# The tree layer on sorted tokens: where registers are read, in what order chunks and biases are computed, and who scales the cells

## The chip, the cores and the metric

One core of a Trainium2 chip runs the kernel. The metric is the device time of one execution in microseconds (us), the median over several runs; lower is better. The engines work side by side and wait for each other through semaphores: TensorE (PE, matmuls and transposes; its weight loads are shown as PEld), VectorE (DVE), ScalarE (ACT), GpSimd (POOL) and SyncE (SP, which issues DMAs). Every engine has a sequencer that takes its instructions in order. In the profile a q behind an engine's name (PEldq, ACTq, DVEq) is work of that sequencer, such as reading a register from memory.

## The reference, cut to what matters

The whole program is a small vision transformer: 64 images, 8 tokens each, so 512 tokens (T) of 64 features (D), and four blocks of attention and feed-forward. The change concerns the feed-forward of the third block, a decision tree with 255 nodes in 8 levels:

```python
def _L2_ffn_ref(x, w1s, b1s, w2s, b2s):
    flat_x = x.reshape(B * S, D)
    current = jnp.zeros((T,), dtype=jnp.int32)
    for _ in range(DEPTH + 1):                      # DEPTH = 7
        all_nodes.append(current)
        score = jnp.einsum('td,td->t', flat_x, w1s[current]) + b1s[current]
        all_logits.append(score)
        choice = ((jnp.sign(score) + 1.0) / 2.0).astype(jnp.int32)
        current = current * 2 + choice + 1
    path_weights = jax.nn.gelu(jnp.abs(logits), approximate=False)
    for i in range(DEPTH + 1):
        t_i = jnp.einsum('td,tdo->to', flat_x, w2s[all_nodes[i]]) + b2s[all_nodes[i]]
        out = out + t_i * path_weights[:, i][:, None]
```

Each token takes one path from the root to a leaf. Its output is the sum over the path's nodes of its features times the node's 64x64 matrix plus the node's bias, scaled by the node's path weight.

## The kernel before, in words

The kernel is written by hand: each engine's list of instructions is a function (`@block.scalar`, `@block.vector`, `@block.tensor`), the order in it is the order of execution, and `wait_ge` and `then_inc` on semaphores tie the engines together. No planner is involved. `nth("name")` is the wait for a named step, `evac` (L503 to L505) is ScalarE's wait, copy and increment, `link` (L781) makes VectorE wait for its own last result, `table_for` (L514) makes ScalarE load a function table early, and `stay_busy(b, n)` (L1334 to L1338) lets TensorE run n matmuls of 128x512 bf16 on constants, which nobody reads ("fillers").

*Sorting.* After layer norm the tokens are sorted by the subtree of level 2 that they belong to (4 groups). TensorE computes the scores of the top three nodes (L1727), then ranks (L1733) behind fillers, VectorE makes permutation matrices `perm` (L1131), TensorE multiplies the tokens by them into `sorted_t` (L1742), and turns the permutations for the way back (`turn_places`, L1748, copied by ScalarE to `turned`). The sorted tokens lie in four blocks of 128 (Q = 4). A group may begin or end within a block, so at most seven pairs of a block and a group (PAIRS = 7) hold all tokens. VectorE computes which (L1137 to L1146) into `pairs`: seven block numbers and seven group numbers, times 4. Engines read them from memory into registers with `value_load`: ScalarE at L702, TensorE at L1765, VectorE at L1232 (both lists).

*Paths.* TensorE computes all scores (L1755), ScalarE takes their absolute value and GELU into `pathw`, VectorE derives the one-hot path `onehot` level by level (L1166) and masks `pathw` with it in two halves (L1169). `reduce_sum` over parts of it (L1174, L1182) gives the weights `upath` of nine chunks.

*Rounds.* A chunk k (CHUNKS = 9) is two nodes of each group's subtree of a level. Per chunk VectorE multiplies the tokens by the two weights (`spread_token`, L1190) into `zbuf`, TensorE transposes the four blocks (`transpose_z`, L1773) into bank k % 2, ScalarE copies (`copy_blocks`, L710) the block of each of the seven pairs to `z_t`, and TensorE multiplies each pair by its group's four subtree matrices at level 4 (`pair`, L1788, 128 rows by 256 columns, two passes), summing all chunks in banks 4 to 7. Chunk 0 is the two top levels and runs without pairs (L1804) into banks 2 and 3; 16 instructions of VectorE (`picks`, L1207 and L1209) take from it each token's group into `yacc`. The order on TensorE is: seven register loads, 20 fillers, transposes 0 and 1, chunk 0, chunks 1 and 2, transposes of `pathw` (L1815), chunks 3 and 4, root and bias products (L1823, L1825), chunk 5, then 21 pairs of chunks 6, 7 and 8 interleaved so that banks 4 to 7 finish one after another (`tree_done`). VectorE adds root and bias (L1219, L1222) before it spreads chunks 6 to 8.

*Cells.* A cell is one pair's output: 128 tokens by four subtrees by 64. VectorE prepares the rope tables (L1229, L1230), reads 14 registers (L1232), and for two cells at a time multiplies by the tokens' masks out of `onehot` (L1239), sums over the four subtrees (L1242) and adds the result to the block of `yacc` (L1246). `unsort(b)` (L1833 to L1838) multiplies block b of `yacc` by `turned`; it waits until b + 4 cells are added. VectorE then adds the residual (L1249), and the next block begins: TensorE transposes expert weights (L1867, L1874), runs 13 fillers and waits for `f7_ready`, the normalized features (L817), transposing them at L1882.

Of the kernel before, what the change touches and what calls it, by code (L numbers as in the profile page):

```python
# [80 lines left out]
def vit_tower(nc, a, rope_dram, rel_dram, out):  # L81
    ctx = ExitStack()
    with ctx:
# [19 lines left out]
                           "sorted_tr", "turned2_mm", "turned3_mm", "pathw_tr0", "pathw_tr1", "tree_b2", "unsorted"),  # L103
            "sort_by_act": ("sorted_ready", "turned0", "turned1", "xso_ready", "tree_abs0", "tree_abs1", "tree_gelu0",
                            "tree_gelu1", "turned2", "turned3", "pathw_t0", "pathw_t1"),
            "sort_by_dve": ("x6_parts", "groups_ready", "groups_moved", "perm0", "perm1", "perm2", "perm3",
                            "pairs_ready", "tree_choice0", "tree_choice1", "pathw_ready0", "pathw_ready1",
                            "tree_picked"),
# [46 lines left out]
        turned, _, picked = views(region_a[:, 6 * T:14 * T], (Q, T), (3 * T,), (2, 4 * D))  # L155
# [18 lines left out]
        _, pathw_t = views(region_b, (12, T), (2, T))  # L174
# [53 lines left out]
        steps = sb("steps", [1, 64])  # L228
        pairs = sb("pairs", [1, 2 * PAIRS], mybir.dt.int32)
# [12 lines left out]
        FIRST_CHUNK = {7: 1, 6: 5, 5: 7}  # L242
# [39 lines left out]
        def by_pos1(ap):  # L282
            return ap.rearrange("p c (g j) -> p c g j", j=SEQ)

# [217 lines left out]
        def _(act):  # L502
# [185 lines left out]
            for b in range(2):  # L688
                evac(turned[:, b, :], bank[5 + b][:, :], f"turned{b}_mm", 1, f"turned{b}")
# [8 lines left out]
            for b in range(2, Q):  # L698
                evac(turned[:, b, :], bank[(None, None, 7, 4)[b]][:, :], f"turned{b}_mm", 1, f"turned{b}")
            table_for(ACT.Sqrt)  # L700
            act.wait_ge(*nth("pairs_ready"))
            block_of = [act.value_load(pairs[0:1, i:i + 1], min_val=0, max_val=Q - 1) for i in range(PAIRS)]  # L702

            def copy_blocks(k):

                if k >= 3:
                    act.wait_ge(sem("tree_main"), k - 2)
                act.wait_ge(sem("z_tr"), k + 1)
                for i in range(PAIRS):
                    last = act.activation(z_t[:, k % 3, i * P:(i + 1) * P], bank[k % 2][:, ds(block_of[i] * P, P)],  # L710
                                          ACT.Copy)
                last.then_inc(sem("z_t_ready"), 1)

            evac(z_t[:, 0, 0:T], bank[0][:, :], "z_tr", 1, "z_t_ready")
            for k in range(1, 4):
                copy_blocks(k)
# [61 lines left out]
        def _(dve):  # L778
# [389 lines left out]
            for half, nodes in enumerate((slice(PARENTS, NODES), slice(0, PARENTS))):  # L1168
                dve.tensor_tensor(pathw[:, :, nodes], pathw[:, :, nodes], onehot[:, :, nodes], ALU.mult)\  # L1169
                    .then_inc(sem(f"pathw_ready{half}"), 1)  # L1170

            def node_weights(lv):
                n0, n = 2 ** lv - 1, 2 ** (lv - 5)
                return dve.reduce_sum(upath[:, :, FIRST_CHUNK[lv]:FIRST_CHUNK[lv] + n, :]  # L1174
                                      .rearrange("p q c s -> p q (c s)"),
                                      pathw[:, :, n0:2 * n0 + 1].rearrange("p q (t l) -> p q l t", t=16), axis=X)

            dve.wait_ge(*nth("pathw_ready1"))
            for k, lv in ((0, 2), (CHUNKS - 1, 4)):
# [3 lines left out]
                if k == 0:  # L1183
                    link(last)

                    def spread_token(k):

                        if k >= 2:
                            dve.wait_ge(sem("z_tr"), k - 1)
                        dve.tensor_tensor(zbuf[:, k % 2, :, :, :], bc(xso[:, :, 0:D], 2, 2), bc(upath[:, :, k, :], 3, D),  # L1190
                                          ALU.mult).then_inc(sem("z_ready"), 1)

                    spread_token(0)
                    link(node_weights(7))
                    spread_token(1)
# [18 lines left out]
            spread_token(4)  # L1214
            spread_token(5)
            dve.wait_ge(*nth("tree_picked"))
            dve.wait_ge(*nth("tree_b2"))
            for q in range(Q):
                last = dve.scalar_tensor_tensor(out=yacc[:, q, :], in0=tiles(2)[:, q, :], scalar=pathw[:, q, 0:1],  # L1219
                                                in1=yacc[:, q, :], op0=ALU.mult, op1=ALU.add)  # L1220
            link(last)
            link(dve.tensor_tensor(yacc[:, :, :], yacc[:, :, :], tiles(3), ALU.add))  # L1222
            spread_token(6)
            spread_token(7)
            spread_token(8)

            dve.wait_ge(sem("rope_in"), W["rope_in"])
            for n in range(2):
# [3 lines left out]
            block_of, subs_of = ([dve.value_load(pairs[0:1, n + i:n + i + 1], min_val=0, max_val=most)  # L1232
                                  for i in range(PAIRS)] for n, most in ((0, Q - 1), (PAIRS, 4 * (GROUPS - 1))))
            for b in range(4):
                mine = range(2 * b, min(2 * b + 2, PAIRS))
                dve.wait_ge(sem("tree_done"), b + 1)
# [777 lines left out]
```

## Time and profile before

| what | us |
|---|---|
| median of 3 runs | 276.69 |
| lowest, highest of them | 275.40, 277.52 |
| the profiled execution, its own time | 275.93 |
| its span, first to last instruction | 274.2 |
| TensorE busy, VectorE busy, ScalarE busy | 244.0, 135.7, 119.5 |
| the tree on sorted tokens, from sorted_t to the last unsorting matmul | 136.7 to 199.8 |

The times in the rows below are microseconds from the start of the span. An engine can be busy in the profile with fillers, so TensorE's 244.0 us say little of how much work it has. "Idle before" names who released the engine from its last wait; "issue" there means that nothing which the profile shows was waited for. The mean granted clock of TensorE over the whole span is 0.941 of 2.4 GHz; the clock has two levels, 1.2 and 2.4 GHz.

### The profile page before, as it was taken

What the parts mean: (1) busy time and instruction counts of PE and PEld (TensorE: products, weight loads), DVE (VectorE), ACT (ScalarE), POOL (GpSimd) and SP (SyncE); (2) the same over time, 40 slices, a digit from 0 to 9 for tenths busy, and PEclk for the clock granted to TensorE, in tenths of its full rate; (3) what the DMA queues carried; (4) which work ended last, traced back from release to release, by engine and by line L of the source; (5) the groups of instructions that cost most, each with busy time, mean ns of one, the idle gap of its engine ahead of it and who ended that gap; (6) DMA issues with size and microseconds to landing.
All of it is one profiled execution on the core that took longest, in us unless ns stands there. A gap on an engine that the chain in (4) does not pass through costs nothing.

```text
span 274.2 us, 4133 instructions
## 1 busy us (share of the span) xinstructions
PE 244.0 (89%) x1494; PEld 148.0 (54%) x1494; DVE 135.7 (50%) x417; ACT 119.5 (44%) x266; POOL 22.2 (8%) x46
## 2 busy tenths in 40 slices
PE   5898989989999999888959999795799989899995
PEld 1563556436953344665435887683764645643322
DVE  6235738498062553636567600806550556364542
ACT  4256455456649854553073440310054223529410
POOL 8202200000000010300000000000000000004100
PEclk9999997999999999979998999599658999999998
DMA  7925039999900000004000000000000000000000
GB/s 144 197 53 141 14 95 223 161 157 155 135 2 0 0 4 0 0 2 164 2 0 1 1 2 0 0 2 0 0 0 0 4 0 0 4 0 0 2 0 19
DMA packets 31564, 11.55 MB, mean 42 GB/s; under 512 B 29777, under 2 KB 30968, under 8 KB 31416
## 3 DMA queue, kind: packets, MB, share of 16 engines
q1 hardware_dynamic: 31192, 10.81, 24.1%
q10 hardware_dynamic: 352, 0.48, 0.7%
q8 instruction: 12, 0.20, 0.3%
q14 instruction: 8, 0.07, 0.1%
HBM read 11.09 MB, written 0.13 MB: 41 GB/s over the span
## 4 chain that ended last, share of the span: by engine, by line
PE 62%; DVE 20%; issue 5%; ACT 4%; DMA 3%; DVEq 3%; SPq 1%; POOL 0%; ACTq 0%
PE bank L1338 9%; PE bank L1788 4%; DMA region_a<-in_x_dram 3%; PE bank L1937 3%; PE bank L1939 3%; PE bank L1596 3%; DVE comp L938 3%; DVEq L1232 3%; PE bank L1571 2%; PE bank L1837 2%; PE bank L1693 2%; DVE wide L970 2%; SPq L325 1%; PE bank L1702 1%; PE bank L1517 1%
## 5 line engine op out<-in xcount | busy, mean ns | idle before, releaser
L1338 PE MATMUL bank<-other_b,ident_b 128*128 128x512 bf16 x242 | 64.9, 415 | 7.3 <-POOL other_b L444 3.3
L1338 PEld LDWEIGHTS bank<-other_b,ident_b 128*128 128x128 bf16 x242 | 24.2, 106 | 38.5 <-issue 14.1
L505 ACT ACTIVATE region_b<-bank 128x512 f32<-128x512 f32 (+3 forms) x38 | 20.3, 562 | 28.5 <-PE bank L1773 4.5
L517 ACT ACT_TABLE_LOAD x21 | 26.9, 1283 | 1.8 <-PEq L2002 1.4
L1788 PE MATMUL bank<-w2s,region_b 128*128 x98 | 23.6, 391 | 0.0
L1788 PEld LDWEIGHTS bank<-w2s,region_b 128*128 128x128 f32 x98 | 19.0, 199 | 2.5
L468 POOL TENSOR_TENSOR xc<-mv,h 128x256 f32<-128x256 f32 x8 | 4.9, 617 | 171.2 <-DVE var L806 96.8
L710 ACT ACTIVATE region_b<-bank 128x128 f32 x56 | 10.3, 312 | 17.6 <-PE bank L1773 17.6
L505 ACT ACTIVATE region_a<-bank 128x512 f32<-128x512 f32 (+2 forms) x26 | 14.1, 599 | 6.4 <-PE bank L1702 2.8
L938 DVE TENSOR_REDUCE comp<-bank 128x32 f32<-128x512 f32 x16 | 10.1, 684 | 8.8 <-PE bank L1668 6.4
L1309 DVE TENSOR_TENSOR region_b<-region_a,bank 128x512 f32<-128x512 f32 (+1 forms) x12 | 7.5, 683 | 10.9 <-PE bank L1937 7.0
L505 ACT ACTIVATE region_b<-bank,cols 128x512 f32<-128x512 f32 x10 | 6.6, 685 | 9.6 <-PE bank L1947 4.9
L1837 PE MATMUL bank<-yacc,region_a 128*128 128x64 f32 x32 | 6.5, 388 | 4.8 <-DVE yacc L1246 4.8
L510 ACT ACTIVATE rs<-var 128x4 f32<-128x4 f32 (+1 forms) x10 | 2.1, 205 | 19.5 <-DVE var L806 13.4
L970 DVE TENSOR_TENSOR wide<-comp,same 128x512 f32<-128x512 f32 x16 | 10.1, 686 | 0.1
L505 ACT ACTIVATE w_m<-bank 128x512 f32<-128x512 f32 x2 | 1.2, 597 | 20.1 <-PE bank L1867 20.1
L1837 PEld LDWEIGHTS bank<-yacc,region_a 128*128 128x128 f32 x32 | 6.2, 296 | 5.3 <-DVE yacc L1246 5.3
L1596 PE MATMUL bank<-region_a,f_w 64*128 64x512 f32 x32 | 8.3, 618 | 0.0
L1693 PE MATMUL bank<-ident,wide 128*128 128x128 f32 x32 | 5.4, 317 | 3.1 <-DVE wide L970 3.1
L1773 PE MATMUL bank<-ident,region_b 128*128 128x128 f32 x36 | 6.0, 307 | 2.2 <-DVE region_b L1190 2.2
L1219 DVE SCALAR_TENSOR_TENSOR yacc<-bank,region_a,yacc 128x64 f32<-128x64 f32 x4 | 0.9, 277 | 14.2 <-PE bank L1825 14.2
L1190 DVE TENSOR_TENSOR region_b<-xso,upath 128x512 f32<-128x512 f32 x9 | 6.0, 689 | 2.2 <-PE bank L1773 2.1
(365 smaller groups left out, 415.7 us busy)
## 6 DMA issues: line engine op xcount, KB each, us to landing
w2s<-in_L_ffn_w2s_dram SPq DMA_DIRECT2D x2, 1792.0 KB, 21.1
region_a<-in_x_dram SPq DMA_DIRECT2D x4, 448.0 KB, 8.8
f_w<-in_L_ffn_W_dram SPq DMA_DIRECT2D x4, 256.0 KB, 5.2
region_b<-in_rope_dram SPq DMA_DIRECT2D x1, 1024.0 KB, 4.8
w_nat<-in_L_ffn_w_dram SPq DMA_DIRECT2D x2, 256.0 KB
region_c<-in_L_tok_weight_dram ACTq DMA_DIRECT2D x1, 400.0 KB, 4.4
w2e_nat<-in_L_ffn_w_dram SPq DMA_DIRECT2D x1, 340.0 KB
padded<-in_L_attn_Wv_dram SPq DMA_DIRECT2D x2, 128.0 KB
```

Source lines behind the costliest of these rows:

```text
L505: return act.activation(dst, src, func, **kw).then_inc(sem(done), 1)
L517: act.activation(table_probe[:, tables[0]:tables[0] + 1], table_probe[:, 0:1], func)
L710: last = act.activation(z_t[:, k % 3, i * P:(i + 1) * P], bank[k % 2][:, ds(block_of[i] * P, P)], ACT.Copy)
L938: dve.reduce_max(comp[:, 4 * n:4 * n + 4, :], bank[b][:, :].rearrange("p (k g j) -> p k j g", k=4, g=GRP), axis=X)\
L970: dve.tensor_tensor(wide[:, n % 4, :].rearrange("p (k g j) -> p k g j", k=4, g=GRP), bc(comp[:, 4 * n:4 * n + 4, :], 2, GRP), bc(bc(same[: ...
L1232: block_of, subs_of = ([dve.value_load(pairs[0:1, n + i:n + i + 1], min_val=0, max_val=most) for i in range(PAIRS)] for n, most in ((0, Q ...
L1338: pe.matmul(bank[b][:, :], ident_b[:, :], bc(other_b[:, :], 1, 4), start=True, stop=True)
L1596: pe.matmul(bank[4 + 2 * s + c][:, :], f1_w1[rows, i, c * P:(c + 1) * P], x4_twice[rows, :], start=True, stop=True).then_inc(sem("f1_up"), 1)
L1693: last = pe.transpose(bank[TURNED_BANKS[h]][:, k * P:(k + 1) * P], wide[:, h % 4, k * P:(k + 1) * P], ident[:, :])
L1788: return pe.matmul(pair_out(i).rearrange("p (t o) -> p t o", t=4), z_t[:, k % 3, i * P:(i + 1) * P], pair_weights(k, i), start=(k == 1 and ...
L1837: last = pe.matmul(tiles(2)[:, q, :], turned[:, b, tok(q)], yacc[:, b, :], start=(b == 0 and q == 0), stop=(b == Q - 1), skip_group_check= ...
L1937: last = pe.matmul(b[:, :], w13_m[rows, j, i, :], x[rows, :], start=True, stop=True)
```

## The change

- *Fillers:* ahead of the ranks 2 instead of 4, ahead of the sort's matmuls 3 instead of 4, and ahead of the first transpose 4 instead of 20.
- *Registers:* pair 0 and pair 6 always have fixed numbers, so five of seven are read per list (`cells_of`). ScalarE reads them before it copies `xso`, TensorE one behind each of five groups of two fillers, VectorE in two groups of five between the spreads of chunks 3, 4 and 5.
- *Order of chunks:* chunk 0 is now the middle level (level 4's weights), of pairs, chunks 1, 2, 4, 5 level 7, chunks 6, 7 level 6, chunk 8 level 5, and chunk 3 the top. `pathw`'s lower half is masked first, the weights of chunk 0 follow, then the upper half; level 7's weights are reduced in two parts.
- *Root and biases:* root products are computed ahead of TensorE's registers into bank 3 and copied to `root_out`; transposes of `pathw` follow chunk 0, and the bias products follow chunk 1, copied to `tree_bias` by ScalarE. VectorE reads both from SBUF after its last spread. The picks come after spread 7.
- *Copies:* each of the seven block copies increments its semaphore, and each pair waits for its own copy. ScalarE copies the four `turned` matrices after GELU; its square-root table is loaded after the top chunk's copy.
- *Cells:* VectorE copies the masks of the seven cells to `cell_masks` between spreads 5 and 6. ScalarE scales the cells 0 to 5, a subtree at a time (24 activations of 128x64), into seven places of `picked`; VectorE scales cell 6, adds the four subtrees in two steps (`add_cells`), and adds to `yacc`.

```diff
+        MID_CHUNK, TOP_CHUNK = 0, 3
+        LEVEL_CHUNKS = {7: (1, 2, 4, 5), 6: (6, 7), 5: (8,)}
...
+        def cells_of(eng, first, step):
+
+            inner_cells = [eng.value_load(pairs[0:1, first + i:first + i + 1], min_val=0, max_val=step * (Q - 1))
+                           for i in range(1, PAIRS - 1)]
+            return [0, *inner_cells, step * (Q - 1)]
+
+        def z_copies(k, i=PAIRS - 1):
+
+            if k == TOP_CHUNK:
+                return k * PAIRS + 1
+            return k * PAIRS + i + 1 - (PAIRS - 1 if k > TOP_CHUNK else 0)
...
             evac(sorted_t[:, :], bank[4][0:D + 5, :], "sorted_mm", 1, "sorted_ready")
-            for b in range(2):
-                evac(turned[:, b, :], bank[5 + b][:, :], f"turned{b}_mm", 1, f"turned{b}")
+            act.wait_ge(*nth("pairs_ready"))
+            block_of = cells_of(act, 0, 1)
             evac(xso[:, :, :], tiles(2, D + 5), "sorted_tr", 1, "xso_ready")
...
+            for b in range(Q):
+                evac(turned[:, b, :], bank[(5, 6, 7, 4)[b]][:, :], f"turned{b}_mm", 1, f"turned{b}")
+            evac(root_out[:, :, :], bank[3][:, 4 * D:8 * D].rearrange("p (q d) -> p q d", q=Q), "root_mm", 1, "root_out")
...
+            copy_blocks(0)
+            copy_blocks(1)
             for c, n in ((0, P), (1, NODES - P)):
                 evac(pathw_t[0:n, c, :], bank[2 + c][0:n, :], f"pathw_tr{c}", 1, f"pathw_t{c}")
-            for k in range(4, CHUNKS):
+            copy_blocks(2)
+            evac(tree_bias[:, :, :], tiles(2), "tree_b2", 1, "tree_bias")
+            act.wait_ge(sem("tree_main"), TOP_CHUNK - 2)
+            evac(z_t[:, TOP_CHUNK % 3, 0:T], bank[TOP_CHUNK % 2][:, :], "z_tr", TOP_CHUNK + 1, "z_t_ready")
+            table_for(ACT.Sqrt)
+            for k in range(TOP_CHUNK + 1, CHUNKS):
                 copy_blocks(k)
+            act.wait_ge(*nth("masks_of_cells"))
+            for b in range(3):
+                act.wait_ge(sem("tree_done"), b + 1)
+                for i in (2 * b, 2 * b + 1):
+                    for t in range(4):
+                        last = act.activation(picked_of(i)[:, t * D:(t + 1) * D], pair_out(i)[:, t * D:(t + 1) * D],
+                                              ACT.Copy, scale=cell_masks[:, i, t:t + 1])
+                last.then_inc(sem(f"cells{4 + b}"), 1)
...
+            masked(slice(0, PARENTS), 0)
+            level_weights(MID_CHUNK, 4)
+            spread_token(0)
+            masked(slice(PARENTS, NODES), 1)
+            node_weights(7)
+            spread_token(2)
+            level_weights(TOP_CHUNK, 2)
+            spread_token(3)
             node_weights(6)
-            link(node_weights(5))
-            spread_token(2)
-            spread_token(3)
-
-            dve.wait_ge(sem("tree_main"), 1)
+            node_weights(5)
+            block_of = cells_of(dve, 0, 1)
+            spread_token(4)
+            subs_of = cells_of(dve, PAIRS, 4)
+            spread_token(5)
+            for i in range(PAIRS):
+                mask = onehot[:, :, 15:31][:, ds(block_of[i], 1), ds(subs_of[i], 4)].rearrange("p q t -> p (q t)")
+                last = dve.tensor_copy(cell_masks[:, i, :], mask)
+            last.then_inc(sem("masks_of_cells"), 1)
+            spread_token(6)
+            spread_token(7)
+
+            dve.wait_ge(sem("tree_main"), TOP_CHUNK + 1)
...
+            spread_token(8)
             dve.wait_ge(*nth("tree_picked"))
-            dve.wait_ge(*nth("tree_b2"))
...
+            def add_cells(*cells):
+
+                n = len(cells)
+                four = picked[:, 2 * cells[0]:2 * cells[0] + 2 * n, :].rearrange("p (i a) o -> p i a o", a=2)
+                link(dve.tensor_tensor(four[:, :, 0, :], four[:, :, 0, :], four[:, :, 1, :], ALU.add))
+                link(dve.tensor_tensor(inner[:, 0:n, :], four[:, :, 0, 0:D], four[:, :, 0, D:2 * D], ALU.add))
...
-            stay_busy(4, 4)
+            stay_busy(4, 2)
...
-            stay_busy(5, 4)
+            stay_busy(5, 3)
...
-            subs_of = [pe.value_load(pairs[0:1, PAIRS + i:PAIRS + i + 1], min_val=0, max_val=4 * (GROUPS - 1))
-                       for i in range(PAIRS)]
+            for q in range(Q):
+                last = pe.matmul(bank[3][:, (Q + q) * D:(Q + q + 1) * D], sorted_t[0:D, tok(q)], w2low[0:D, 20, :],
+                                 start=True, stop=True)
+            last.then_inc(sem("root_mm"), 1)
+            pe.wait_ge(*nth("xso_ready"))
+            subs_of = [0]
+            for i in range(1, PAIRS - 1):
+                stay_busy(2, 2)
+                subs_of.append(pe.value_load(pairs[0:1, PAIRS + i:PAIRS + i + 1], min_val=0, max_val=4 * (GROUPS - 1)))
+            subs_of.append(4 * (GROUPS - 1))
...
             def pair(k, i):
 
+                pe.wait_ge(sem("z_t_ready"), z_copies(k, i))
...
-            stay_busy(3, 20)
+            stay_busy(2, 4)
             transpose_z(0)
+            pe.wait_ge(*nth("turned3"))
+            outputs(0)
             transpose_z(1)
...
+            transpose_z(2)
+            outputs(1)
+            transpose_z(3)
+            pe.wait_ge(*nth("pathw_t1"))
+            for q in range(Q):
+                for c, n in ((0, P), (1, NODES - P)):
+                    last = pe.matmul(tiles(2)[:, q, :], pathw_t[0:n, c, tok(q)], b2s[0:n, c, :],
+                                     start=(c == 0), stop=(c == 1))
+            last.then_inc(sem("tree_b2"), 1)
+            outputs(2)
             transpose_z(4)
...
```

## Rows read from the trace of the kernel before

**Rows 1.** The chain that ended last: start us, us, what (x matmuls)

```profile
133.05 3.60 PE bank L1742 x12
...
140.01 2.83 issue
...
142.84 6.11 PE bank L1338 x20
...
148.95 0.45 PE bank L1773 x4
...
150.07 1.99 PE bank L1804 x8
...
152.50 3.02 PE bank L1788 x14
...
167.74 0.36 PE bank L1823 x2
...
168.10 0.59 PE bank L1825 x4
...
170.00 0.98 PE bank L1825 x4
...
173.17 1.13 PE bank L1773 x4
...
189.20 0.16 DVEq L1239
...
194.44 5.38 PE bank L1837 x24
...
202.54 5.42 PE bank L1338 x13
```

**Rows 2.** The timeline: start us, us, engine, line, what [idle before it]

```profile
131.02 0.20 DVE L1119 TENSOR_TENSOR in_group<-top_turns 128x16 bf16<-128x16 f32 x1
...
142.32 1.07 ACT L505 ACTIVATE region_a<-bank 128x512 f32<-128x512 f32 x2
...
143.08 1.29 DVE L1169 TENSOR_TENSOR region_a<-region_a 128x512 f32<-128x512 f32 x2
...
147.00 0.31 DVE L1182 TENSOR_REDUCE upath<-region_a 128x4 f32<-128x64 f32 x2
...
186.57 0.76 DVE L1239 TENSOR_TENSOR region_a<-bank,region_a 128x256 f32<-128x256 f32 x2 [7.91 <-issue]
...
187.99 0.59 PE L1788 MATMUL bank<-w2low,region_b 128*128 x2
...
192.01 1.10 PE L1837 MATMUL bank<-yacc,region_a 128*128 128x64 f32 x8 [3.43 <-DVE yacc L1246]
...
204.47 0.76 DVE L817 TENSOR_TENSOR fn<-xc,rs 128x256 f32<-128x256 f32 x2
```

**Rows 3.** Single lines, their instructions: min/median/max ns, first and last start

```profile
L1765 PEldq TENSOR_LOAD <-pairs x7: 295/304/484, 138.0 to 142.2; - x7
...
L702 ACTq TENSOR_LOAD <-pairs x7: 273/275/480, 141.4 to 145.1; - x7
...
L1232 DVEq TENSOR_LOAD <-pairs x14: 296/302/547, 177.5 to 185.7; - x14
...
L571 ACT ACTIVATE padded<-bank x6: 197/197/197, 41.5 to 42.0; 64x64 f32<-64x64 f32 x6
```

**Rows 4.** Busy us by stretch (PE, PEld, DVE, ACT, POOL), then TensorE's granted clock

```profile
167.00:171.00 4.00, 3.97 (x24) 3.31 (x23) 0.00 (x0) 0.00 (x0) 0.00 (x0) 0.88 0.00 0
...
193.00:200.00 7.00, 5.68 (x28) 5.56 (x27) 2.77 (x7) 0.00 (x0) 0.00 (x0) 0.57 0.00 0
```

**Rows 5.** Groups of instructions by form, 128 to 200 us: busy us, mean ns

```profile
L710 ACT ACTIVATE region_b<-bank 128x128 f32 x56 | 10.3, 312 | 17.6 <-PE bank L1773 17.6
...
L1190 DVE TENSOR_TENSOR region_b<-xso,upath 128x512 f32<-128x512 f32 x9 | 6.0, 689 | 2.2 <-PE bank L1773 2.1
...
L1246 DVE TENSOR_TENSOR yacc<-yacc,inner 128x64 f32 x7 | 1.6, 225 | 1.0 <-DVE inner L1242 0.2
```

More of the change, by code:

```diff
@@ L1167, in _, with masked, level_weights @@
             dve.wait_ge(*nth("tree_gelu1"))
-            for half, nodes in enumerate((slice(PARENTS, NODES), slice(0, PARENTS))):
+            def masked(nodes, half):
                 dve.tensor_tensor(pathw[:, :, nodes], pathw[:, :, nodes], onehot[:, :, nodes], ALU.mult)\
[L1170 to L1179, printed above, removed]
+                   .then_inc(sem(f"pathw_ready{half}"), 1)
+                dve.wait_ge(*nth(f"pathw_ready{half}"))
+            def level_weights(k, lv):
                 for side in range(2):
@@ L1196, in _, with node_weights @@
-            node_weights(6)
-            link(node_weights(5))
-            spread_token(2)
-            spread_token(3)
-            dve.wait_ge(sem("tree_main"), 1)
+                link(last)
+            def node_weights(lv):
+                n0 = 2 ** lv - 1
+                chunks = LEVEL_CHUNKS[lv]
+                runs = ((0, chunks),) if lv < 7 else ((0, chunks[0:2]), (4, chunks[2:4]))
+                sums = pathw[:, :, n0:2 * n0 + 1].rearrange("p q (t l) -> p q l t", t=16)
+                for at, some in runs:
+                    last = dve.reduce_sum(upath[:, :, some[0]:some[-1] + 1, :].rearrange("p q c s -> p q (c s)"),
+                                          sums[:, :, at:at + 2 * len(some), :], axis=X)
+                    if lv == 7 and at == 0:
+                        link(last)
+                        spread_token(1)
+                link(last)
@@ L1213, in _ @@
             last.then_inc(sem("tree_picked"), 1)
-            spread_token(4)
-            spread_token(5)
+            spread_token(8)
             dve.wait_ge(*nth("tree_picked"))
-            dve.wait_ge(*nth("tree_b2"))
+            dve.wait_ge(*nth("tree_bias"))
             for q in range(Q):
-                last = dve.scalar_tensor_tensor(out=yacc[:, q, :], in0=tiles(2)[:, q, :], scalar=pathw[:, q, 0:1],
+                last = dve.scalar_tensor_tensor(out=yacc[:, q, :], in0=root_out[:, q, :], scalar=pathw[:, q, 0:1],
                                                 in1=yacc[:, q, :], op0=ALU.mult, op1=ALU.add)
             link(last)
[L1222 to L1225, printed above, removed]
+            link(dve.tensor_tensor(yacc[:, :, :], yacc[:, :, :], tree_bias[:, :, :], ALU.add))
             dve.wait_ge(sem("rope_in"), W["rope_in"])
@@ L1231, in _ @@
                 .then_inc(sem("turned_w_ready"), 1)
[L1232 to L1236, printed above, removed]
-                for i in mine:
-                    by = onehot[:, :, 15:31][:, ds(block_of[i], 1), ds(subs_of[i], 4)].rearrange("p q t -> p (q t)")
-                    last = dve.tensor_tensor(picked[:, i % 2, :].rearrange("p (t o) -> p t o", t=4),
-                                             pair_out(i).rearrange("p (t o) -> p t o", t=4), bc(by, 2, D), ALU.mult)
-                link(last)
-                link(dve.reduce_sum(inner[:, 0:len(mine), :],
-                                    picked[:, 0:len(mine), :].rearrange("p i (t o) -> p i o t", t=4), axis=X))
-                for i in mine:
+            def add_cells(*cells):
[3 more added lines that the diff above has]
+                link(dve.tensor_tensor(inner[:, 0:n, :], four[:, :, 0, 0:D], four[:, :, 0, D:2 * D], ALU.add))
+                for i in cells:
@@ L1245, in _ @@
                     to = yacc[:, ds(block_of[i], 1), :].rearrange("p q d -> p (q d)")
-                    dve.tensor_tensor(to, to, inner[:, i % 2, :], ALU.add).then_inc(sem("tree_summed"), 1)
+                    dve.tensor_tensor(to, to, inner[:, i - cells[0], :], ALU.add).then_inc(sem("tree_summed"), 1)
                     dve.wait_ge(sem("tree_summed"), i + 1)
+            for b in range(2):
+                dve.wait_ge(*nth(f"cells{4 + b}"))
+                add_cells(2 * b, 2 * b + 1)
+            dve.wait_ge(sem("tree_done"), 4)
```

95 lines of the change are left out of this document (38 added, 57 removed).

## Prediction

> **What bounds the kernel now.** I read the chain that ended last first, in order of time, over the stretch in which the tree runs on sorted tokens. It is TensorE's for most of the way from 142.84 us to the last pair, which ends at 188.58 us [rows 1, 2], with four places where TensorE does nothing useful. First, 2.83 us of "issue" from 140.01, then 20 fillers of 6.11 us before the first transpose of weighted tokens at 148.95 [rows 1]. Second, after the matmuls of L1825 end at 170.98 the next transpose starts at 173.17, and four of these take 1.13 us instead of 0.45 [rows 1]. Third, behind the last pair TensorE waits for VectorE: the timeline puts 3.43 us idle ahead of the first L1837, released by yacc of L1246, and before that VectorE itself stood 7.91 us under "issue" ahead of L1239 [rows 2]. The rows of L1232 show the cause: 14 register loads between 177.5 and 185.7 us, one each 8.2/13 = 0.63 us [rows 3]. Fourth, the 24 matmuls that end the unsorting take 5.38 us, 1.8 for each 8, where the first 8 took 1.10 [rows 1, 2]; the granted clock is 0.57 over 193 to 200 us [rows 4], mostly the lower level, 1.2 GHz. So what matters is when the first pair starts, what lies between the chunks, and what follows the last pair.
>
> All times below are on the clock of the profile before; the sum comes at the end.
>
> **Fewer fillers ahead of the ranks and the sort (2 of 4, 3 of 4).** VectorE's groups_ready comes at 131.22 [rows 2] while the fillers before it run to some 131.5; the ranks start 0.2 to 0.3 us earlier. The next filler lies under the first perm. I take 0.2 us.
>
> **The opening: root products, registers amid fillers.** TensorE's own seven loads started at 138.0 and came each (142.2 - 138.0)/6 = 0.70 us [rows 3]. The first ones ran while the matmuls up to 140.01 were still executing, so the sequencer reads ahead of the array. Now: the four root products are moved here, at 0.36 us each 1.43 us, 140.0 to 141.45 (L1823's rows) [rows 1]. Then the wait for xso, and five loads with two fillers ahead of each. ScalarE now reads five registers between sorted_t and xso, at (145.1 - 141.4)/6 = 0.62 us [rows 3]: the sort's matmuls end at 136.65 [rows 1], its loads go out behind the copy of sorted_t, and 3.3 us on is 140.0, and xso is there at 140.4. TensorE's five loads then last 140.4 + 5 x 0.70 = 143.9, with ten fillers beneath (0.24 us each at 2.4 GHz). Four more fillers: 144.9. On VectorE the lower half of the masking comes first: 143.08 + 0.65 (half of L1169's 1.29) + 0.05 + 0.31 (the two L1182 reduces) + 0.05 + 0.69 (L1190) gives the first weighted tokens at 144.85 [rows 2, 5]. GELU's second output, which the row of turned's copies at 142.32 follows, comes 0.4 us later by the loads, at 142.8, still before 143.08. On ScalarE four copies of turned at 0.535 us each (1.07/2) [rows 2] and root_out's 0.40 end at 145.3. So the transpose runs 144.95 to 145.4, the first block copy lands 0.35 us later, and the first pair starts at 145.85; I take 145.9. Bounds: 145.6 if copies land faster; if loads and fillers do not overlap and the clock is at its lower level (0.43 us a filler), 141.45 + 5 x (0.70 + 0.86) + 4 x 0.43 + 0.8 = 151.8.
>
> **The rounds.** From the first pair to chunk 6: five chunks of seven pairs at 3.02, the eight remaining transposes at 0.44 (3.52), pathw's transposes 0.88 (twice as many again), the bias products alone 4 x 0.59 = 2.36, the top chunk 1.99 [rows 1]. Sum 15.1 + 3.52 + 0.88 + 2.36 + 1.99 = 23.85, so 169.75. The last 21 pairs are in the same order as before: from the end of chunk 8's transposes, 179.35, to 188.58 is 9.23, near 21 x 0.43. The last pair ends at 178.98, against 188.58: 9.6 us earlier. This holds if each weighted chunk and copy is early. I followed them. VectorE reaches its first five loads at 151.05 and is through at 154.2; chunk 4's tokens are ready at 154.9, needed at 159.6. The second five end at 157.3, chunk 5's tokens 158.0, needed at 162.0. Seven mask copies, at most 0.35 us each, and chunk 6: 161.1, needed at 165.4. Chunk 7 waits for the transpose of chunk 5, 163.2. The 16 picks, moved behind the top chunk, take 3.5: 166.7. Chunk 8's tokens 167.5, needed at 169.3. That is the smallest cover, 1.8 us; every us beyond it is on the path. ScalarE's copies are 7 x 0.184 = 1.3 us a chunk (10.3/56) [rows 5], its table load sits between 157.7 and 159.2 with the next copy due at 160.0. The stall at 171 to 173 us goes, since tree_bias is copied to SBUF near 157 and no spread stands behind its sum. The added wait ahead of every pair is costed at nothing: a pair lasts 0.43 us, the copies come 0.18 apart, and in the trace a transpose, a wait and the next pair follow with no gap (148.95 to 152.50, but for one copy's landing) [rows 1].
>
> **The tail.** The last pairs finish in fours: tree_done at 173.7, 175.4, 178.0 and 178.98. ScalarE scales eight quarters of 128x64 each. Bounds of one: 0.10 us by the spacing of L571 (six between 41.5 and 42.0), 0.31 by a whole L710 that overlaps nothing [rows 3, 5]. I take 0.19, near L710's spacing, so 1.6 with the last landing: 175.3, 177.1, 179.6. VectorE is done with rope by 173 and adds two cells in about 0.45 + 0.3 + 0.75 (two L1246 at 0.225 and their addresses) = 1.5, where the old order needed 2.8 (186.57 to the addresses of the next cells at 189.20): cells 0 to 3 are in by 178.6, the last cell's product at 179.4, cells 4 and 5 at 180.75 and 181.1, cell 6 at 182.0. Unsorting: part 0 from 178.98 to 180.0, part 1 from 180.8, parts 2 and 3 chained: 1.0 each, 183.8. Before, the first part waited 3.43 us [rows 2].
>
> **The clock in the tail.** In 167 to 171 us the granted clock is 0.88 [rows 4] and L1825's last four matmuls take 0.98 instead of 0.59 [rows 1]: it fell while TensorE ran 64-column matmuls back to back, with no gap over 0.4 us. So the new unsorting, also 64 columns wide, may end at 1.2 GHz. I add 0.5 us: 184.3, that is 5.3 us after the last pair instead of 11.24 (199.82 - 188.58). Gain 5.9. The Trainium skill, page "TensorE: Matmul & The Clock Gate", section "HAM oscillation", says that idle gaps of the engine are what lets the clock fall. By that rule the new tail, whose longest gap is 0.8 us, keeps 2.4 GHz, the 13 fillers behind it halve, and the sum below would be 2.5 us lower (256.7); the row at 170 speaks against it.
>
> **Behind the tree.** From 199.82 to f7's transposes at 207.96 is 8.14 us, the last 5.42 of them 13 fillers at 0.42 [rows 1]. VectorE's f7 was ready at 205.23 [rows 2], so at most some 3 us is to be had, if the clock is high; nothing if it stays as low as it was. I take 1.0.
>
> **Sum.** 0.2 + 9.6 + 5.9 + 1.0 = 16.7 us. The profiled execution took 275.93 us (span 274.2, 1.7 around it): 259.2. The median of three was 276.69, 0.8 above it: 260.0 as the forecast for the median. What can be told from no change here is about 1%.
>
> **Rivals.**
> (a) The clock falls in the opening and stays low in and behind the tail. For: the 20 fillers at 142.84 took 0.31 us each in the mean, so some ran at the lower level, and root products of 64 columns now stand there. Against: ten fillers fill the loads. Price: fillers at 0.43 outlast the loads, first pair 2.2 us later; unsorting in four parts of 1.8 instead of 1.0, 1.5 more after what is allowed; no gain behind, 1.0. 260.0 + 4.7 = 264.7.
> (b) ScalarE or VectorE bounds. A scaled quarter at 0.31 us puts the last cells at 181.3 and the end 1.7 us later; mask copies and register loads that overrun the cover of 1.8 us by 1 us add that. 260.0 + 2.7 = 262.7.
> (c) Slower: the sequencer doesn't run ahead across the wait that now stands before each pair. VectorE's L1239 shows what an instruction with register addresses costs if nothing hides it: in the chain 0.16 us in its sequencer [rows 1], and about 0.2 more of issue around it. At 0.37 for each of 56 pairs, 20.7 us comes back and the time is 281. It decides from 16.7/56 = 0.30 us a pair. Against it: the waits at chunk starts cost nothing visible.
> (d) The parts do what they say, but the time was held elsewhere (a DMA, code). Nothing in this stretch waits for a DMA; result within 1%, 276.
>
> **How the numbers follow.** Forecast 0.70, (a) 0.16, (b) 0.09, (c) 0.03, (d) 0.02. The forecast's own bounds: 145.6 for the first pair, clock high to the end and the 3 us behind: 256.5; with (a), (b) and half of the opening's upper bound: 267. Faster by over 1%: 0.70 + 0.16 + 0.09 = 0.95; within 1% 0.02; slower 0.03.
>
> **What would show it.** The first pair about 4 us earlier than the old chunk 0 at 150.07 and the old fillers gone; TENSOR_LOAD rows of VectorE at 151 to 157 and none behind rope; no wait over 0.5 us of TensorE between the first and the last pair, which lie 33 us apart; a wait of L1837 below 1.5 us in total; 24 activations with spacing below 0.2 us; unsorting over 5 us after the last pair. Wrong would be: pairs of more than 3.1 us a chunk (c), a late chunk 8 (b), a clock of 0.5 over the opening (a).

## The result and the profile after

The changed kernel took 259.39 us in the median of four executions (255.07 to 261.12), the kernel before 277.11 (275.4 to 279.35). The ratio is 0.9256, 95% interval 0.9107 to 0.9406. It leaves out executions that fell behind the others by their clock, two of the changed kernel's four, so it lies below the ratio of the medians, and the time that it stands for, some 256 us, is just under the forecast range (256.5 to 267; forecast 260.0). The direction was right, the median lies within 0.6 us of the forecast, and the range was too narrow at its low end. Where that came from is the subject of most of what follows.

The profiled execution took 255.07 us, its span is 253.2. The chain that ended last (start us, us, what):

```profile
137.10 0.71 DVE region_a L1184 x2
...
141.91 0.70 DVE region_b L1226
142.61 0.04 issue
142.66 0.67 PE bank L1831 x4
143.32 0.02 issue
143.35 0.29 ACT region_b L728
143.63 0.14 issue
143.77 3.26 PE bank L1847 x14
147.03 0.44 PE bank L1831 x4
147.47 0.88 PE bank L1866 x8
...
152.24 1.73 PE bank L1874 x16
...
167.01 8.22 PE bank L1847 x38
175.23 0.02 issue
175.26 1.75 ACT region_a L747 x8
...
178.28 3.74 PE bank L1896 x24
182.02 1.69 PE bank L1923 x8
...
184.38 2.98 PE bank L1388 x13
187.36 0.45 PE bank L1938 x4
```

The 2.83 us of issue and the 6.11 us of fillers [rows 1] are gone. The first pair now waits for VectorE's first weighted tokens (L1226) and one copy of ScalarE. Behind it the chain stays on TensorE, without a wait, for 31 us, where before it left it at 171 us. In this execution the 13 fillers (here L1388) take 2.98 us instead of 5.42. The timeline and the rows of `cells_of` (L291) show the other three parts:

```profile
138.73 3.68 PE L1388 MATMUL bank<-other_b,ident_b 128*128 128x512 bf16 x14
...
171.00 3.41 ACT L747 ACTIVATE region_a<-bank,cell_masks 128x64 f32<-128x64 f32 x16 [2.59 <-PE bank L1847]
...
172.78 0.42 DVE L1281 TENSOR_TENSOR region_a<-region_a 128x256 f32<-128x256 f32 x1 [3.32 <-ACT region_a L747]
...
176.06 1.10 PE L1896 MATMUL bank<-yacc,region_a 128*128 128x64 f32 x8
...
178.28 3.74 PE L1896 MATMUL bank<-yacc,region_a 128*128 128x64 f32 x24 [1.11 <-DVE yacc L1285]
```

```profile
L291 DVEq TENSOR_LOAD <-pairs x10: 296/305/554, 149.2 to 155.4; - x10
```

TensorE's loads hide under 14 fillers that run without a gap; VectorE's lie between 149 and 156 us, and its 3.32 us of idle time ahead of the cells are a wait for ScalarE's data, not reading [rows 3]. TensorE follows the last pair (176.08) with the unsorting at once, where it waited 3.43 us [rows 2], and waits 1.11 us once.

Laid side by side from the first x6 score matmul (L1727 before, L1777 after, 129.6 and 127.5 us), in us after it:

| start of | before | after | c_after |
|---|---|---|---|
| that matmul itself, from the span's start | 129.6 | 127.5 | 129.7 |
| first transpose of weighted tokens | 19.2 | 15.2 | 15.1 |
| first pair | 22.7 | 16.3 | 16.3 |
| last pair's second pass | 58.6 | 48.2 | 48.2 |
| last unsorting matmul | 69.8 | 54.1 | 53.7 |
| f7's transposes | 78.2 | 59.7 | 61.1 |
| end of the span | 144.6 | 125.7 | 129.0 |

The starts come from the rows of these lines. The tree became 69.8 - 54.1 = 15.7 us shorter. The profiled executions differ by 20.9 us; 2.1 of the other 5.2 lie ahead of anything that the change touches, and 2.8 (from 8.4 to 5.6) between the tree and f7's transposes. From there to the end of the span it is 66.4, 66.0 and, in c_after, 67.9 us.

### The profile page after: what moved, and what is told of

The parts are those of the page before. It is cut to its first block, busy times and chain, and to the rows that moved or that the text cites. A ratio compares the mean times of both kernels' runs of the same rounds, so it can differ in the third digit from the quotient of the medians.

```text
span 253.2 us, 4104 instructions
## 1 busy us (share of the span) xinstructions
PE 230.6 (91%) x1485; PEld 139.8 (55%) x1485; DVE 133.6 (53%) x423; ACT 125.2 (49%) x292; POOL 22.2 (9%) x46
## 4 chain that ended last, share of the span: by engine, by line
PE 64%; DVE 21%; ACT 5%; DMA 4%; issue 3%; SPq 2%; POOL 1%; DVEq 0%; ACTq 0%
PE bank L1847 9%; PE bank L1388 4%; DMA region_a<-in_x_dram 4%; PE bank L1993 3%; PE bank L1995 3%; PE bank L1646 3%; DVE comp L967 3%; PE bank L1621 2%; PE bank L1743 2%; DVE wide L999 2%; PE bank L1831 2%; PE bank L1567 2%; SPq L345 2%; PE bank L2012 2%; PE bank L1896 1%
## 5 line engine op out<-in xcount | busy, mean ns | idle before, releaser
L1388 PE MATMUL bank<-other_b,ident_b 128*128 128x512 bf16 x233 | 57.5, 387 | 4.7 <-POOL other_b L464 3.3
L1388 PEld LDWEIGHTS bank<-other_b,ident_b 128*128 128x128 bf16 x233 | 21.7, 101 | 31.4 <-issue 5.7
L525 ACT ACTIVATE region_b<-bank 128x512 f32<-128x512 f32 (+4 forms) x40 | 21.1, 558 | 24.3 <-PE bank L1965 3.9
L1847 PE MATMUL bank<-w2s,region_b 128*128 (+1 forms) x98 | 22.0, 380 | 0.0
L728 ACT ACTIVATE region_b<-bank 128x128 f32 (+1 forms) x56 | 10.5, 326 | 9.3 <-PE bank L1831 9.2
L1226 DVE TENSOR_TENSOR region_b<-xso,upath 128x512 f32<-128x512 f32 x9 | 6.2, 691 | 9.5 <-PE bank L1831 6.9
L747 ACT ACTIVATE region_a<-bank,cell_masks 128x64 f32<-128x64 f32 x24 | 5.2, 328 | 3.4 <-PE bank L1847 3.4
L518 POOL TENSOR_TENSOR region_b<-region_a,gates 128x512 f32<-128x512 f32 x4 | 4.1, 1047 | 30.7 <-DVE gates L1065 28.5
L1428 PE MATMUL bank<-region_b 64*128 64x144 f32 x88 | 5.9, 287 | 0.6 <-ACT region_b L556 0.6
L1743 PEld LDWEIGHTS bank<-ident,wide 128*128 128x128 f32 x32 | 3.4, 140 | 5.0 <-issue 4.0
L1428 PEld LDWEIGHTS bank<-region_b 64*128 64x128 f32 x88 | 5.5, 187 | 1.0 <-ACT region_b L556 1.0
## 6 DMA issues: line engine op xcount, KB each, us to landing
padded<-in_L_attn_Wv_dram SPq DMA_DIRECT2D x2, 128.0 KB
```

The costliest lines, as they stand in the source:

```text
L525: return act.activation(dst, src, func, **kw).then_inc(sem(done), 1)
L1388: pe.matmul(bank[b][:, :], ident_b[:, :], bc(other_b[:, :], 1, 4), start=True, stop=True)
L1428: last = pe.matmul(steps[group], tok_w[rows, c, :], px_of(c, c + 1, t)[rows, 0, :, :], start=False, stop=(c == PATCH_STEP - 1), skip_group ...
L1743: last = pe.transpose(bank[TURNED_BANKS[h]][:, k * P:(k + 1) * P], wide[:, h % 4, k * P:(k + 1) * P], ident[:, :])
L1847: return pe.matmul(pair_out(i).rearrange("p (t o) -> p t o", t=4), z_t[:, k % 3, i * P:(i + 1) * P], pair_weights(k, i), start=(k == 0 and ...
```

## Experiments

Ratios are to the kernel before, run on the same chip. Offsets are from the x6 score matmul of the same execution, as in the table.

**The changed kernel again.** No edit.

> The changed kernel again, unedited, as the yardstick. Theory A (the steps of the prediction carry the gain, and what was missed is TensorE's clock level outside the tree): from the transposes of x6 to the last unsorting matmul again 55.5 to 57 us against 71.5 before; the time ahead of that stretch and behind it differs from execution to execution by up to 3 us, always together with the granted clock, and the total lies between 255 and 261. Theory B (the stages outside the tree became shorter by the change itself): the stretch ahead of the x6 transposes is 126.2 us again, about 2.2 us shorter than before, whatever the clock.

257.7 us in the median of 6 (255.37 to 260.49), ratio 0.9317 (0.9264 to 0.9369). The profiled execution took 260.49 us, and the stretches show where (busy us of PE, PEld, DVE, ACT, POOL, then the granted clock):

```profile
42.00:50.00 8.00, 7.96 (x32) 4.59 (x32) 5.21 (x24) 3.41 (x18) 0.62 (x1) 0.57 1.16 219
...
183.00:187.00 4.00, 4.00 (x22) 3.31 (x22) 1.92 (x12) 1.62 (x3) 0.62 (x1) 0.50 0.00 0
...
208.00:218.00 10.00, 9.37 (x72) 6.01 (x69) 6.19 (x14) 2.99 (x5) 0.00 (x0) 0.66 0.00 0
```

and the same stretches of the first execution of it:

```profile
42.00:50.00 8.00, 6.78 (x36) 3.30 (x35) 6.43 (x26) 4.29 (x16) 0.61 (x1) 1.00 1.14 222
...
183.00:187.00 4.00, 3.93 (x25) 2.10 (x24) 2.32 (x14) 3.73 (x7) 0.62 (x1) 0.93 0.00 0
...
208.00:218.00 10.00, 9.05 (x74) 5.40 (x72) 6.18 (x14) 5.32 (x9) 0.00 (x0) 1.00 0.01 2
```

The tree is as long as there (53.7 against 54.1), and the x6 scores start at 129.7 us, where they start in the kernel before. Theory A holds and B falls: what the first pair of profiles differs by ahead of the tree is TensorE's clock, which was at its lower level over 42 to 50 us in one execution of the same code and not in the other. Up to the x6 scores the code is the same in all fourteen traces of this case, and they agree: the scores start at 127.5 to 128.0 us in the three whose granted clock over the first 125 us is 1.00, at 128.4 to 128.9 in the five with 0.99, and at 129.4 to 130.1 in the six with 0.97. The first execution of the changed kernel, c_after and the kernel before:

```profile
0.00:125.00 125.00, 112.17 (x788) 64.95 (x789) 66.40 (x217) 70.62 (x142) 16.49 (x40) 1.00 0.52 83
```

```profile
0.00:125.00 125.00, 114.13 (x778) 65.77 (x779) 64.67 (x205) 70.32 (x140) 16.21 (x39) 0.97 0.52 81
```

```profile
0.00:125.00 125.00, 112.56 (x778) 65.51 (x779) 64.60 (x205) 70.31 (x140) 16.23 (x39) 0.97 0.52 81
```

The lower level at 210 to 217 us is a third such place. From f7's transposes to the end of the span seven traces, both kernels among them, take 66.0 to 66.4 us, and the seven with a stretch of the lower level some 19 us behind the start of f7's transposes take 67.8 to 68.2.

**Single parts in the old kernel.** Registers early:

```diff
             spread_token(5)
+            block_of, subs_of = ([dve.value_load(...) for i in range(PAIRS)] for n, most in (...))
             dve.wait_ge(*nth("tree_picked"))
...
-            block_of, subs_of = ([dve.value_load(...) for i in range(PAIRS)] for n, most in (...))
```

> The old kernel with VectorE's 14 register loads moved under its 14 us of idle time behind spread 5. Theory A: VectorE starts on the first cells at 183.3 instead of 186.6 on the clock of the profile before, the tail from the last pair to the last unsorting matmul falls from 11.2 to about 8 us, 3 to 4.5 us in all. Rival (the loads were hidden behind the pairs anyway, as the last pair ends only at 188.6): under 1 us.

271.66 us, ratio 0.9817 (0.9754 to 0.9880), about 5 us. The tail from the last pair to the last unsorting matmul is 8.3 us (68.1 - 59.8) instead of 11.2, and ahead of the first cells VectorE now waits for TensorE:

```profile
185.32 0.76 DVE L1239 TENSOR_TENSOR region_a<-bank,region_a 128x256 f32<-128x256 f32 x2 [5.69 <-PE bank L1788]
```

instead of 7.91 us for nothing [rows 2]. Theory A's place and its 3 us in the tail are borne out. In this execution (274.8 us, the longest of four) a low clock in the opening took 1.2 of them back; where the rest of the median's 5 us lies was not profiled.

Spreads early:

```diff
+            spread_token(6)
+            spread_token(7)
             dve.wait_ge(*nth("tree_picked"))
             dve.wait_ge(*nth("tree_b2"))
...
-            spread_token(6)
-            spread_token(7)
```

> The old kernel with the spreads of chunks 6 and 7 ahead of the wait for the bias products. Theory A: TensorE's 2.2 us idle at 171 us go, and with them the lower clock behind it (1 us): 2.5 to 3.5 us less. Rival (the fall of the clock comes from the 64-column products, not from the idle time): the idle goes, but a stretch at the lower level stays behind the bias products, so 2 us or a little less.

274.65 us, ratio 0.9966 (0.9926 to 1.0006): under 1 us, a miss of both. The last pair starts 3.1 us earlier (55.5), so the stall is gone, but the last unsorting matmul only 2.0 (67.8), since VectorE's register loads, not the pairs, set when the cells begin (again 7.91 us of issue ahead of L1239). Two lines of its chain:

```profile
168.88 0.59 PE bank L1825 x4
...
169.83 1.06 PE bank L1825 x4
```

The clock falls within the bias products as before [rows 1], though TensorE has no idle time there: the rival's half was right for this execution. In the profiled executions f7's transposes start 2.9 us earlier (75.3), and 1.7 of them go again behind that place (68.1 us to the end instead of 66.4), since the lower level stood at 224 to 231 us, where it didn't in that of before. What the median's 1 us is made of was not profiled.

Few fillers:

```diff
-            stay_busy(3, 20)
+            stay_busy(3, 4)
             transpose_z(0)
```

> The old kernel with 4 instead of 20 fillers ahead of the first transpose. Theory A: the transposes start at 145.4 instead of 148.95, 3.5 us less, if the clock comes back at the same moment. Rival (the fillers buy the clock back): the first chunks run at the lower level for longer, and less than 2 us of it remain.

275.06 us, ratio 0.9980 (0.9945 to 1.0016): nothing. The first transpose starts 3.4 us earlier (15.8), the first pair 0.3 us earlier (22.4), the last pair 1.1 (57.5). TensorE's timeline and the stretch of 143 to 150 us:

```profile
141.70 1.88 PE L1338 MATMUL bank<-other_b,ident_b 128*128 128x512 bf16 x4 [2.80 <-issue]
...
146.95 3.62 PE L1804 MATMUL bank<-w2low,region_b 128*128 128x256 f32 x8
```

```profile
143.00:150.00 7.00, 5.65 (x18) 4.05 (x17) 5.11 (x12) 2.69 (x10) 0.00 (x0) 0.50 0.01 2
```

The four fillers took 0.47 us each, and chunk 0 3.62 us instead of 1.99 [rows 1]. The rival holds: behind 2.8 us of idle time the 20 fillers bought the clock back for nearly the price they cost.

**All three in the old kernel.**

> The old kernel with all three single edits (early registers, early spreads, 4 fillers), which alone gave 1.8, 0.3 and 0.2%. If they are independent the sum is 2.3%, 6.5 us. Theory A (each one's gain was held back by the next wait, so that only together they shorten the path): last pair 5 to 6 us earlier after the start of x6's scores than the 58.6 of before, last unsorting matmul at +62 to +64 instead of +69.8, 7 to 9 us in all. What the changed kernel has beyond that (54) is then due to the filled register loads, the pairs-first order and the tail.

267.9 us, ratio 0.9719 (0.9632 to 0.9806), 7.5 us; last pair at 53.8, last unsorting matmul at 60.1. Alone the three gave 1.8, 0.3 and 0.2%, together 2.8: more than the sum of 2.3, though the intervals don't exclude the sum. In the tree it is clear: the last unsorting matmul comes 9.7 us earlier (69.8 - 60.1), alone 1.7, 2.0 and 0.8. That is theory A, and more of it than expected there (+62 to +64), though the last pair gained 4.8 and not 5 to 6.

**The same with its register loads filled.**

```diff
-            subs_of = [pe.value_load(...) for i in range(PAIRS)]
+            subs_of = []
+            for i in range(PAIRS):
+                stay_busy(3, 2)
+                subs_of.append(pe.value_load(...))
```

> three_alone with two fillers ahead of each of TensorE's seven register loads (14 in all). There the clock was at its lower level from 140.2 to 150.5, over the opening and the first chunks. Theory A (that stretch is what separates its last pair, +53.8, from the changed kernel's +48.2, more than the order of the chunks): the clock stays up, last pair at +49.5 to +51, 3 to 4 us less than three_alone's 267.9. Rival (the order of the chunks, pairs first and a copy for each pair, carries it): last pair at +52.5 or later, 1 us less or nothing.

261.89 us, ratio 0.9496 (0.9429 to 0.9563). The granted clock of the opening:

```profile
139.00:143.00 4.00, 3.95 (x18) 1.30 (x15) 3.76 (x11) 3.92 (x7) 0.00 (x0) 1.00 0.00 0
143.00:150.00 7.00, 4.74 (x28) 4.08 (x28) 6.62 (x20) 3.70 (x17) 0.00 (x0) 1.00 0.01 2
```

and of the last root and bias products:

```profile
164.00:167.00 3.00, 3.00 (x21) 2.66 (x22) 0.06 (x1) 0.00 (x0) 0.00 (x0) 1.00 0.00 0
```

Fourteen more fillers made the kernel 6 us faster. The last pair came at 51.5, between the two theories: 2.3 us of the 5.6 to the changed kernel's 48.2 were the clock. The other 3.3 lie in what the change does besides (pairs first, five loads instead of seven, root products ahead); no run parts them, but the root and bias products between the pairs take 3.9 us here and 1.7 in the changed kernel.

**The changed kernel without the fillers amid the loads.**

```diff
             for i in range(1, PAIRS - 1):
-                stay_busy(2, 2)
```

> The changed kernel without the ten fillers between TensorE's register loads; the four fillers behind them stay. Theory A (after only_few_fillers, where the clock stayed at its lower level from 139.6 to 149.9): the clock falls in the opening, the first pairs run at 0.86 instead of 0.43 us each, last pair at +50 to +52 instead of +48.2, 2 to 3.5 us slower. Rival (the page's rule that only long idle gaps count; TensorE idles 3.5 us here, in five pieces of 0.7 with nothing between them): the same fall, but a time within 1 us, since the clock is back before the pairs.

263.06 us, ratio 0.9545 (0.9463 to 0.9627), 5.4 us more than the changed kernel in the medians. The last pair comes at 50.2, as theory A had it, and the first chunk shows the price:

```profile
143.18 1.89 PE L1388 MATMUL bank<-other_b,ident_b 128*128 128x512 bf16 x4 [2.46 <-issue]
...
146.38 4.56 PE L1846 MATMUL bank<-w2low,region_b 128*128 128x256 f32 x14 [0.46 <-ACT region_b L728]
```

(3.26 us before the edit). What it lost beyond that came behind the last pair, where the clock was at its lower level over 183 to 193 us in this execution; whether the bare opening brought that about isn't shown.

**The changed kernel with 20 fillers ahead of the first transpose.**

> The changed kernel with 20 instead of 4 fillers ahead of the first transpose; the ten amid the loads stay. Theory A (these 16 cost their 0.24 us each, less the 0.5 us that TensorE now waits for VectorE's first tokens): 3.3 us slower, last pair at +51.5 instead of +48.2, clock high. Rival (something else would hold the first pair back): under 1 us.

260.69 us, ratio 0.9403 (0.9324 to 0.9482), 3.0 us more than the changed kernel in the medians; last pair at 51.3, 3.1 later. Theory A. With the clock kept up by the fillers amid the loads, the 16 others cost what they last.

**The changed kernel with VectorE's registers and masks behind rope.** The ten loads and the seven mask copies moved behind the rope tables, nothing else.

> The changed kernel with VectorE's ten register loads and seven mask copies behind the rope tables, ahead of the first cells. Theory A: ten loads of 0.63 us and the copies of 0.8 us put masks_of_cells at about +49 instead of +31, ScalarE's 24 scalings start there instead of +43.5 and end 5.2 us later, last unsorting matmul at +58 to +59: 4 to 5 us slower. Rival (they would hide beside the last pairs): under 1 us.

265.97 us, ratio 0.9577 (0.9470 to 0.9684), 8.3 us more in the medians; last unsorting matmul at 60.3, 6.2 to 6.6 later. From there to the end its profiled execution is as long as c_after's (75.2 us against 75.3), so the rest of the 8.3 is not placed. VectorE's timeline, with 5.23 us of reading ahead of the mask copies:

```profile
176.11 1.37 DVE L1275 COPY cell_masks<-region_a 128x4 f32<-128x4 f32 x7 [5.23 <-issue]
```

The whole kernel moved by more than the 4 to 5 us expected; the place is the expected one.

**The changed kernel with all cells on VectorE.** ScalarE's 24 scalings are gone; VectorE multiplies by `cell_masks`, sums with one reduce for two cells and adds, as before the change.

```diff
+            for b in range(4):
+                dve.wait_ge(sem("tree_done"), b + 1)
+                for i in mine:
+                    last = dve.tensor_tensor(picked_of(i)..., pair_out(i)..., bc(cell_masks[:, i, :], 2, D), ALU.mult)
+                link(last)
+                link(dve.reduce_sum(inner[:, 0:len(mine), :], cells..., axis=X))
...
```

> The changed kernel with all seven cells scaled and summed by VectorE as before, its masks copied and registers read early as in the change. Theory A (VectorE's 2.8 us for two cells bounds the tail once registers are there): first cells at +43.5, cell 6 added at about +53.5 instead of 52, last unsorting matmul at +55.5 instead of 54: 1 to 2 us slower. Rival (ScalarE's help is the whole gain of the tail): 4 us or more slower.

258.57 us, ratio 0.9356 (0.9268 to 0.9444): not to be told from the changed kernel's 0.9317, and a miss of both theories. The last unsorting matmul comes at 53.8, as in c_after (53.7). The timeline of the last cell and of the unsorting:

```profile
180.81 0.23 DVE L1281 TENSOR_TENSOR yacc<-yacc,inner 128x64 f32<-128x64 f32 x1
...
179.38 3.44 PE L1881 MATMUL bank<-yacc,region_a 128*128 128x64 f32 x24 [1.11 <-DVE yacc L1281]
```

VectorE adds the last cell at 181.04, 3.9 us after the unsorting began (177.16), against 3.4 in the changed kernel. Both are early enough for the fourth part, so ScalarE's work, the part that the change is partly named after, gives nothing that these runs can see.

**Fillers in the gap of the unsorting.**

```diff
             unsort(0)
+            stay_busy(3, 4)
             for b in range(1, Q):
```

> The changed kernel with four fillers between the first and the second part of the unsorting, where TensorE waits 1.1 us for VectorE. Theory A (the clock falls in or behind the tail because light 64-column matmuls and the wait follow each other): the lower level between 180 and 190 us is gone or shorter, f7's transposes start at +59.5 instead of up to +61.1, and with less of it behind, 0.5 to 2 us less than the changed kernel's 257.7. Rival (four fillers are too few against eight light matmuls each side): the fall is there as before, no change.

255.81 us in the median of 6, ratio 0.9273 (0.9221 to 0.9324): 1.9 us below c_after in the medians, with overlapping intervals, so in the whole time the gain is not shown. The profile is clearer:

```profile
183.00:187.00 4.00, 3.69 (x34) 3.17 (x34) 1.92 (x13) 1.42 (x3) 0.19 (x1) 1.00 0.00 0
187.00:190.00 3.00, 3.00 (x17) 1.65 (x16) 1.55 (x7) 2.25 (x5) 0.43 (x1) 1.00 0.00 0
```

The lower level behind the tree is gone, up to the end of the work. From the last unsorting matmul to f7's transposes it is 4.9 us, here and in split_tail, which has the same fillers, against 5.6 in the first execution of the changed kernel and 7.3 to 7.5 in c_after, undo_act_cells and undo_fillers: two executions against four. This execution had the lower level ahead of the pairs instead, which came 1.3 us later (first pair at 17.6).

**Cell 5 on VectorE, cell 4 added alone.** gap_fillers, and VectorE adds cell 4, scales cells 5 and 6 and adds them.

> gap_fillers, with cell 5 scaled by VectorE instead of ScalarE and cell 4 added alone as soon as ScalarE has it. Theory A (the second part of the unsorting needs only cell 4): it starts about 0.9 us earlier, last unsorting matmul 0.5 us earlier than in gap_fillers if the last part is not held up by cell 6. Rival (TensorE's four parts in a row bound the tail, as undo_act_cells showed, which lost only 0.1 us to a slower VectorE): the same time as gap_fillers.

256.46 us, ratio 0.9298 (0.9251 to 0.9346): the rival's answer, no gain over gap_fillers. In its timeline the second part begins earlier and the third waits:

```profile
178.40 1.00 PE L1901 MATMUL bank<-yacc,region_a 128*128 128x64 f32 x8
179.86 2.00 PE L1901 MATMUL bank<-yacc,region_a 128*128 128x64 f32 x16 [0.46 <-DVE yacc L1285]
```

## Why the prediction came out as it did

*Opening.* Right in its path: on the clock of the profile before (2.18 us later) the first pair was forecast for 145.9 and came at 143.77 + 2.18 = 145.95. The bound by VectorE's first tokens was right too, 144.85 against 142.61 + 2.18 = 144.79. Rival (a) priced a low clock there at 2.2 us, and bare_opening lost 2.0 at the last pair, though 5.4 in the medians of the whole.

*Rounds.* Forecast: the last pair ends at 178.98; it ended at 176.08 + 2.18 = 178.26. The bias products took 1.73 us, not 2.36. No cover failed. Rival (c) is refuted: seven pairs with a wait each take 3.02 us, as before. So is rival (d), by the ratio.

*Tail.* Forecast for the last unsorting matmul 184.3, found 182.02 + 2.18 = 184.20, by two errors that cancel: the last pair ended 0.7 us early, and from there the unsorting took 5.9 us instead of 5.3, since its second part started 2.2 us after the first instead of 1.8 and the last three took 3.74 instead of 3.5 with what was allowed for the clock. ScalarE's scalings come 0.21 us apart (3.41 / 16), where the sum had 0.19 and the sign to look for was below 0.2; it cost nothing, for by undo_act_cells nothing here needed ScalarE. The prediction argued the gain as one of two changes, registers and ScalarE. undo_early_regs and undo_act_cells part them: 6 us and nothing.

*The clock.* The row against the page was read right in one half. In only_early_spreads the clock falls amid 64-column products with no idle time, and in the first execution of the changed kernel it falls in the unsorting (0.64 over 179 to 183 us). But such products alone don't decide it. three_alone and three_filled run the same root and bias products in the same order, as densely (busy 3.00 of 3.00 us over 164 to 167), and their clock stays at 1.00. In the changed kernel the bias products amid pairs, 1.73 us without the root products, didn't bring it down either. And gap_fillers, which only fills 1.1 us of idle time, kept it up. So idle time beside light matmuls seems to count as well, but what decides it in a single execution stays open. The rule of the page "TensorE: Matmul & The Clock Gate" (the Trainium skill, section "HAM oscillation"), that idle gaps let the clock fall, fits gap_fillers and not only_early_spreads. The 256.7 us that the prediction worked out by it are nearer to the first profiled execution's 255.07 than its own 259.2 (to c_after's 260.49 they are not), but not for the rule's reason: the clock fell within the unsorting in both.

*The step that failed* is the sum's account of TensorE's clock outside the tree. Behind the tree it took 1.0 us; that measured 2.8 in the first profiled execution and 1.0 (8.4 to 7.4) in the second, because the lower level fell before the 13 fillers in one and on them in the other. Ahead of the tree the sum had no term, where the same code began its x6 scores at 127.5 and at 129.7 us. Nor had it one behind f7's transposes, where c_after lost 1.5 us against before (67.9 to 66.4) and the first execution gained 0.4. With all three good the time is 255, with none 260.5. The low end of the range, 256.5, allowed the 3 us behind the tree but none of the 2.2 ahead. It was also worked out from the profiled execution's 259.2: the three bounds named give up 0.3 + 0.5 + 2.0 = 2.8 us, which from the median's 260.0 is 257.2. The tree itself was forecast at 0.2 + 9.6 + 5.9 = 15.7 us and is 15.7, the last figure by luck: up to the last pair it gained 10.4 and not 9.8, behind it 5.3 and not 5.9.

## What to carry to other kernels

Registers read from memory cost 0.6 to 0.7 us each here, on the sequencers of TensorE, VectorE and ScalarE: put them under an engine's idle time, and on TensorE put fillers between them. In bare_opening 2.46 us of idle time put the first transpose off by 0.3 us, the clock that fell behind it cost most of the 2.0 at the last pair. Parts of a change that alone give nothing can be needed for each other: few fillers gave 0.2% in the old kernel and are worth 3 us in the new. Before crediting an engine with a gain by helping another, look whether a third one's chain is longer than both.

## What the runs showed that I had not expected

Adding 14 fillers of 0.24 us made a kernel 6 us faster (three_alone to three_filled). And one program spreads over 6 us between executions (255.07 to 261.12) by where TensorE's lower level falls: mean granted clocks of 0.990 and 0.959 went with 255.07 and 260.49 us. Between these two it is made up in three places, 2.2 us ahead of the tree, 1.8 between the tree and f7's transposes and 1.9 behind them. That can hide an edit worth 2 us in the whole time, as with gap_fillers; the traces, stage by stage, show it.
